# PE's order within a half, two stack copies moved to units 1 and 5, and the last block's first tile projected within the stream

### What does this kernel compute?

```python
q1, k1, q2, k2, v = (heads(x @ w.T) for w in (q1_w, k1_w, q2_w, k2_w, v_w))
attn1 = softmax(einsum('bhqd,bhkd->bhqk', q1, k1) / sqrt(32))
attn2 = softmax(einsum('bhqd,bhkd->bhqk', q2, k2) / sqrt(32))
o = einsum('bhqk,bhkd->bhqd', attn1 - lam * attn2, v)
x = layernorm(x + merge(o) @ o_w.T)
w1q, w2q, w3q = (clip(round(w / mean|w|), -1, 1) * mean|w| for w in (w1, w2, w3))
h1, h3 = x @ w1q.T, x @ w3q.T
out = layernorm(x + (silu(h1) * h3) @ w2q.T)
```

### Which lines change?

In each half PE now does the scores, then its part of a side job, then the transposes; before, the transposes stood between the scores and the side job. The stacks of heads 2 and 3 of the first block, which were copied ahead of the loop, are issued at units 1 and 5. The first of the last block's four tiles gets an output projection as a thirteenth "out" job at slot 254 (`UNITS - 2`), with residual and norm by the code of the earlier tiles; the second tile's projection takes the first one's place at unit 258. The last block's counters are renumbered for three tiles in place of four in the first norm.

```diff
 def stack_at(i, h):
+    if i == 0:
+        return (None, None, 1, 5)[h]
...
 def out_slot(t):
+    if t == NTILE:
+        return UNITS - 2
     return TILE0 - 6 if t == 0 else tile_base(t - 1) + 1
...
+    table[out_slot(NTILE)] = ("out", NTILE, None)
...
+    def l_order(ln, tt):
+        return QT - 1 + tt if ln else tt - 1
...
     def last_flip(pe, tt):
-        pe.wait_ge(l_normed, tt + 1)
+        if tt:
+            pe.wait_ge(l_normed, l_order(0, tt) + 1)
+        else:
+            pe.wait_ge(y_ok, NTILE + 1)
...
     def tensor_program(pe):
             for a in range(2):
                 if u < UNITS:
                     scores(pe, u, a)
+                side_job(pe, u - 1 + a, 1 - a)
                 if 0 <= u - LAG < UNITS:
                     flip(pe, u - LAG, a)
-                side_job(pe, u - 1 + a, 1 - a)
             if u == UNITS + 2:
-                last_project(pe, 0)
-        last_project(pe, 1)
+                last_project(pe, 1)
         last_flip(pe, 0)
         last_project(pe, 2)
...
     def normalise(act, t, ln):
-        dst = ffn.y[:, t % 2, :] if ln == 0 else ffn.fin[:]
+        dst = ffn.fin[:] if ln else tail.y[:, 0, :] if t == NTILE else ffn.y[:, t % 2, :]
...
     def vector_tail(dve):
-        last_residual(dve, 1)
-        for tt in range(QT - 1):
-            last_y_lo(dve, tt)
-            last_normalise(dve, 0, tt + 1)
-            if tt + 2 < QT:
-                last_residual(dve, tt + 2)
+        last_y_lo(dve, 0)
+        for tt in range(2, QT):
+            last_residual(dve, tt)
+            last_y_lo(dve, tt - 1)
+            last_normalise(dve, 0, tt)
         last_y_lo(dve, QT - 1)
...
             if u == UNITS + 3:
-                last_residual(dve, 0)
+                last_residual(dve, 1)
...
             if u == UNITS + 4:
-                last_normalise(dve, 0, 0)
+                last_normalise(dve, 0, 1)
...
     def sync_program(sp):
         load_stack(sp, 0, 1)
         store_job(sp, 6)
-        load_stack(sp, 0, 2)
-        load_stack(sp, 0, 3)
         load_w(sp, 6)
         for u in range(END):
...
-            for i in range(1, NSTEP):
+            for i in range(NSTEP):
                 for h in range(G):
                     if u == stack_at(i, h):
                         load_stack(sp, i, h)
...
-            for t in range(NTILE):
+            for t in range(NTILE + 1):
                 if u == out_slot(t) - 3:
                     load_tile(sp, t)
```

More of the change, by code:

```diff
@@ L612, in last_hidden @@
             else:
-                pe.wait_ge(l_step, 3 if f == 1 else 2 * QT - 1)
+                pe.wait_ge(l_step, 2 * l_order(0, 1 if f == 1 else QT - 1) + 1)
         else:
@@ L759, in normalise @@
     def normalise(act, t, ln):
-        dst = ffn.y[:, t % 2, :] if ln == 0 else ffn.fin[:]
+        dst = ffn.fin[:] if ln else tail.y[:, 0, :] if t == NTILE else ffn.y[:, t % 2, :]
         act.wait_ge(shifted[ln], t + 1)
-        if ln == 0 and t >= 2:
+        if ln == 0 and 2 <= t < NTILE:
             act.wait_ge(step[1], 2 * (t - 2) + 1)
@@ L835, in scalar_program @@
                     split_wo_hi(act, c)
-            for t in range(NTILE):
+            for t in range(NTILE + 1):
                 if u == out_slot(t) + 3:
                     normalise(act, t, 0)
-                if u == tile_base(t) + PERIOD + 4:
+                if t < NTILE and u == tile_base(t) + PERIOD + 4:
                     normalise(act, t, 1)
@@ L1011, in last_moments @@
     def last_moments(dve, ln, tt):
-        done = 2 * (QT * ln + tt)
+        done = 2 * l_order(ln, tt)
         dve.wait_ge(l_step, done + 1)
@@ L1020, in last_residual @@
         dve.wait_ge(l_res_in[tt // 2], 16)
-        dve.wait_ge(l_projected, tt + 1)
+        dve.wait_ge(l_projected, tt)
         nc.vector.tensor_tensor(tail.z[:, tt, :], psum[:, tt, :], tail.res[:, tt, :], ALU.add).then_inc(l_step, 1)
@@ L1026, in last_normalise @@
         dst = tail.z if ln else tail.y
-        dve.wait_ge(l_powed, QT * ln + tt + 1)
+        dve.wait_ge(l_powed, l_order(ln, tt) + 1)
         nc.vector.tensor_scalar(dst[:, tt, :], tail.z[:, tt, :], l_mv[:, ln, tt, 0:1], l_rstd[:, ln, tt:tt + 1], ALU.subtract,
@@ L1143, in last_power @@
     def last_power(pool, ln, tt):
-        pool.wait_ge(l_stat, QT * ln + tt + 1)
+        pool.wait_ge(l_stat, l_order(ln, tt) + 1)
         nc.gpsimd.tensor_tensor(l_mv[:, ln, tt, 1:2], l_mv[:, ln, tt, 1:2], eps[:], ALU.add).then_inc(eps_added[ln], 1)
@@ L1181, in gpsimd_program @@
                 split_w_lo(pool, w)
-        for tt in range(QT):
+        for tt in range(1, QT):
             last_power(pool, 0, tt)
@@ L1335, in store_last_tile @@
     def store_last_tile(sp, tt):
-        sp.wait_ge(l_normed, QT + tt + 1)
+        sp.wait_ge(l_normed, l_order(1, tt) + 1)
         sp.dma_start(out[T - QB + tt * P:T - QB + (tt + 1) * P, :], tail.z[:, tt, :]).then_inc(l_stored, 16)
@@ L1383, in sync_program @@
                     load_ffn_weights(sp, k)
-            for t in range(NTILE):
+            for t in range(NTILE + 1):
                 if u == out_slot(t) - 3:
                     load_tile(sp, t)
-                if u == tile_base(t) + PERIOD + 6:
+                if t < NTILE and u == tile_base(t) + PERIOD + 6:
                     store_tile(sp, t)
```

### What did one profiled run look like?

One profiled execution on the slowest core, in us unless ns is written; L12 is line 12 of the kernel. 1 busy time (PEld: TensorE's weight loads), 2 busy tenths in 40 slices (PEclk: granted clock), 3 DMA queues, 4 the chain that ended last, 5 costly groups with the idle time before them and its releaser, 6 DMA issues.

```text
span 1242.4 us, 30626 instructions
## 1 busy us (share of the span) xinstructions
PE 1181.4 (95%) x11482; PEld 945.5 (76%) x11482; DVE 1002.4 (81%) x1857; ACT 1024.3 (82%) x2009; POOL 975.0 (78%) x650
## 2 busy tenths in 40 slices
PE   8899999999999999979999999999999999999998
PEld 6788788788777778768778788787787787876753
DVE  3568888797999998779889889898898898988643
ACT  4588888867888788889899899899998998999530
POOL 2678878667878889888889889888898898899332
PEclk9899999999999999999999999999999999999999
DMA  7939987875698786773085353441563534320300
GB/s 233 250 131 236 282 224 263 237 195 154 206 282 260 221 244 188 218 212 91 19 200 127 92 128 96 123 120 36 141 153 87 129 101 118 95 73 11 107 1 34
DMA packets 129811, 189.98 MB, mean 153 GB/s; under 512 B 13120, under 2 KB 70720, under 8 KB 129280
## 3 DMA queue, kind: packets, MB, share of 16 engines
q1 hardware_dynamic: 129664, 188.02, 54.6%
HBM read 132.39 MB, written 54.39 MB: 150 GB/s over the span
## 4 chain that ended last, share of the span: by engine, by line
PE 51%; ACT 19%; DVE 11%; issue 10%; DMA 5%; SPq 4%; ACTq 0%; POOL 0%; POOLq 0%; DVEq 0%
PE psum L462 11%; PE psum L447 11%; ACT e L677 10%; PE psum L475 9%; PE psum L507 6%; ACT mixT L685 5%; DVE nmax L853 5%; PE psum L557 4%; PE psum L620 3%; PE psum L532 3%; DMA q_raw<-in_wff 2%; SPq L1254 2%; DVE q_tern L989 2%; PE psum L631 2%; PE psum L544 1%
## 5 line engine op out<-in xcount | busy, mean ns | idle before, releaser
L853 DVE TENSOR_REDUCE nmax<-psum 128x1 f32<-128x1024 f32 x512 | 623.8, 1219 | 134.8 <-PE psum L462 132.7
L677 ACT ACTIVATE e<-psum,nmax 128x1024 f32<-128x1024 f32 x512 | 582.9, 1139 | 95.8 <-DVE nmax L853 90.0
L1131 POOL TENSOR_TENSOR e<-e 128x1024 f32<-128x1024 f32 x254 | 603.4, 2376 | 21.2
L1128 POOL TENSOR_SCALAR e<-e,coef 128x1024 f32<-128x1024 f32 x254 | 284.4, 1120 | 160.3 <-DVE coef L864 157.0
L462 PE MATMUL psum<-k_st,q_st 96*128 96x512 f32 x1024 | 362.3, 435 | 31.6 <-ACT e L677 28.5
L685 ACT ACTIVATE mixT<-psum 128x512 f32<-128x512 f32 x512 | 319.3, 624 | 36.7 <-PE psum L475 33.6
L475 PEld LDWEIGHTS psum<-ident,e 128*128 128x128 f32 x2048 | 257.4, 141 | 69.7 <-issue 1.5
L475 PE MATMUL psum<-ident,e 128*128 128x128 f32 x2048 | 309.1, 273 | 0.7 <-ACT mixT L685 0.7
L462 PEld LDWEIGHTS psum<-k_st,q_st 96*128 96x128 f32 x1024 | 170.7, 192 | 77.0 <-ACT e L677 37.8
L507 PE MATMUL psum<-mixT,v_st 128*32 128x128 f32 x4096 | 138.1, 276 | 0.0
L507 PEld LDWEIGHTS psum<-mixT,v_st 128*32 128x32 f32 x4096 | 104.1, 109 | 21.6 <-issue 17.7
(11 more groups left out here) (116 smaller groups left out, 1269.9 us busy)
## 6 DMA issues: line engine op xcount, KB each, us to landing
k_st<-qk_parts SPq DMA_DIRECT2D x189, 256.0 KB, 5.1
q_st<-qk_parts SPq DMA_DIRECT2D x189, 128.0 KB, 3.0
q_raw<-in_wff SPq DMA_DIRECT2D x48, 352.0 KB, 6.0
qk_parts<-p_out_lo SPq DMA_DIRECT2D x64, 256.0 KB, 2.6
qk_parts<-p_out_hi SPq DMA_DIRECT2D x64, 256.0 KB, 3.3
p_w_raw<-in_w SPq DMA_DIRECT2D x40, 256.0 KB, 5.6
v_st<-v_rows SPq DMA_DIRECT2D x16, 512.0 KB, 5.7
w_ternary<-q_tern SPq DMA_DIRECT2D x24, 176.0 KB, 5.2
```

The lines of the kernel that those rows point to most:

```text
L677: nc.scalar.activation(e[:, n % E_RING, a, :], score_bank[a].rearrange("p b k -> p (b k)"), ACT.Exp, bias=nmax[:, a, n % 2:n % 2 + 1], acc ...
L853: nc.vector.tensor_reduce(nmax[:, a, n % 2:n % 2 + 1], score_bank[a], axis=AX.XY, op=ALU.max, negate=True).then_inc(maxed[a], 1)
L1128: nc.gpsimd.tensor_scalar(e[:, n % E_RING, 1, :], e[:, n % E_RING, 1, :], coef[:, n % SUMS:n % SUMS + 1], 1.0, ALU.mult, ALU.mult).then_in ...
L1131: nc.gpsimd.tensor_tensor(e[:, n % E_RING, 0, :], e[:, n % E_RING, 0, :], e[:, n % E_RING, 1, :], ALU.add).then_inc(blended_pool, 1)
```

### How fast was the old version?

| what | before |
|---|---|
| time, median of 3 (lowest to highest) | 1246.6 us (1246.38 to 1251.06) |
| the profiled execution's own time; its span | 1244.22 us; 1242.4 us |
| busy of the span: PE, DVE, ACT, POOL | 1181.4, 1002.4, 1024.3, 975.0 us |
| 40 to 60 us: PE busy, granted clock, DMA share | 15.82 us of 20, 0.91, 0.98 |
| 480 to 800 us: PE, DVE, ACT busy of 320 us | 306.3, 269.0, 294.0 us |
| 800 to 1130 us: PE, DVE, ACT busy of 330 us | 322.0, 287.5, 309.2 us |
| chain that ended last, by engine | PE 51%, ACT 19%, DVE 11%, issue 10% |

### What happened to the run time?

Change in run time: +3.5%.

| | before | after |
|---|---|---|
| time, median | 1248.7 us (1246.38 to 1251.06, 4 runs) | 1292.4 us (1290.01 to 1293.64, 4 runs) |
| ratio, 95% interval | | 1.035 [1.0331, 1.037] |
| span of the profiled execution | 1242.4 us | 1290.9 us |
| maximum of unit 8 starts at | 74.2 us | 69.0 us |
| from there to unit 104 | 461.7 us | 474.3 us |

The kernel is 44 us slower. The unit times are read from the trace: DVE takes two row maxima in a unit, in order, so the 512 of them mark where every unit stands; units are counted from 0. The head has become 5.2 us shorter. The stream loses all of it and 43 us more, most of that between units 104 and 248: 35.6 us, or 0.25 us in each unit.

The account below looks back on a forecast made before the run. In the attention stream PE (97% busy) and ACT (93%) feed each other, with little to spare. Terms 2 - 5 - 3 = -6 took 1246.6 to about 1240.5 us, and 1 us of clock to 1239.5; range 1226 to 1257.

Parts of the forecast that it names:

- The head: Before the stream: with two stack copies issued at units 1 and 5, weights land earlier; 5 us gained of 5.2.
- the price of the order: Attention stream: side job between scores and transposes takes some ACT slack, no work moved; 0 to 4 us lost, 2 taken.
- The second wait: Attention stream: PE stood 18.0 us for the side bank that DVE frees; no change in it was forecast.
- The rival: Attention stream: later transposes starve ACT, 78 more waits of 0.32 us, 25 us, kernel 1264 us; chance of slower 0.22.
- the 1 us that the prediction put on the clock: Head: half-speed PE clock after the stop may give another 1 us gain.
- The tail: Kernel's end: first projection moves into the stream, one of 2.82 us leaves the last chain; 3 us gained.

### Why was the prediction wrong?

**The main cause.** The kernel takes 1292.4 us in place of 1248.7 us because PE's new order puts the side job of a half, and that job's wait for its bank, ahead of the transposes that ACT must copy out before its next exponential. With the old order alone put back the kernel took 1241.8 us, so the order costs 50.5 us. With the new order kept, evacuating one half later on ACT gave back 31.6 us, freeing the side banks earlier on DVE gave back 19.2 us, and both together 45.5 us. Neither edit was tried on the old order, so a part of these gains may be more than the order's own loss.

**The step that failed: the price of the order.** The prediction said that the order moves no work, that PE's total per half stays, that ACT loses some slack, and put 2 us on it; that term measured 50.5 us. The first half of this is right: from transposes to transposes a hidden-layer half that waits for no bank took PE 1.82 us (797.46 to 799.28) and 1.85 us before (775.54 to 777.39). What was mis-sized is the slack. The transposes used to end about half a microsecond before ACT took them up (777.99 and 778.53 us), and the side job now ahead of them takes 0.9 us (798.37 to 799.28 us). So the reserve was used up and ACT waited: 132.7 us in 208 waits from 200 to 1130 us, against 24.8 us in 78. The reserve stood in the timeline before the change and was not read off.

**Why small waits add up here.** In the new order ACT and PE form a closed loop with the side job inside it: an exponential starts at 792.62 us, the scores that need its bank at 793.87, the side job at 794.44, the transposes at 795.35, their evacuation at 796.05 and the next exponential of the same half at 796.55, 3.93 us later. In the old order the transposes come right behind the scores, so that loop is shorter by the side job, 0.9 us, which runs beside it. The 48 units between 104 and 248 in which both parts of a side job are hidden layer took 4.30 us on average against 4.07 us before, and with both edits on ACT and DVE 4.08 us. ACT was 93% busy between 480 and 1130 us before, so it has hardly any time in which to catch up.

ACT took its instructions in the order of the program here, although a later one could have gone first: the row maximum of 790.19 us had ended at 791.41, but its exponential started only at 792.62, behind an evacuation for which ACT had stood idle 0.49 us. The Trainium skill, page PSUM — Partial Sum Buffer, section Engine vs sequencer instructions, calls the queues of ScalarE, VectorE and GpSimdE strict FIFO; the trace agrees for ACT by these times.

**The second wait was not in the prediction.** It listed 18 us for which PE stood before a side bank, as a sign of how the engines feed each other, but did not ask what the order does to it. A side job that starts right behind the scores reaches the wait earlier, and DVE frees the bank only after a row maximum, the reciprocals and the coefficient. The chain of the changed kernel shows it (start, us, what):

```profile
802.96 0.72 DVE nmax L865
...
804.00 0.16 DVE factors L872
...
804.27 0.43 DVE f_g_lo L961
...
804.74 1.08 PE psum L517 x32
805.83 0.59 PE psum L485 x4
```

The transposes (L485) start 1.1 us after the bank comes free, and ACT is behind them. In the old order they stand ahead of that wait. Half of the order's price does not need it: with the new order in the first half of a unit only, where no bank is waited for, the kernel took 1267.5 us.

**The rival had the right mechanism and half the price.** The prediction gave as the strongest way to the other side that later transposes starve ACT, at 78 more waits of 0.32 us, 25 us. In fact there were 130 more, and the mean rose to 0.64 us (132.7 / 208); the price was 50.5 us. It had been given the lower chance, beside the statement that PE "can still run ahead where ACT is the later one". PE could not run far, since its next scores wait for the exponential that ACT was late with: the weight loads of scores stood for it 39.7 us in 106 cases, against 25.1 us in 41.

**The head.** The prediction put 5 us on the two stack copies that no longer stand ahead of the weights. The mechanism is right: the 3.75 and 1.47 us stops are gone, and unit 8 starts 5.2 us earlier. The granted clock from 40 to 80 us, 0.91 before, is 1.00, and from 0 to 40 us it fell from 0.96 to 0.91; the 1 us that the prediction put on the clock was not told apart from the rest. The prediction took most of these 5 us to stay, and the traces do not bear this out: with the old order put back, unit 8 starts 5.3 us earlier than in the kernel before, but unit 96 only 1.0 us (503.3 and 504.3 us). The bytes did not go to an empty stretch: with the old order put back the DMA engines' share from 80 to 120 us is 0.87, where it was 0.77, and from 70 to 510 us the waits of ACT and DVE for weights in transfer are 10.5 us in place of 6.8 us. That the moved copies cause these waits was not tried.

**The tail.** The prediction put 3 us on the projection moved into the stream. The projection does leave the tail, but its residual and statistics, 1.3 us on DVE, now stand between the blends of the last two units, on the chain to the last transposes. From the last row maximum to the end it took 83.4 us with the old order put back, 1.5 us less than the 84.9 us before. The changed kernel took 85.0 us; there a projection took 3.47 us in place of 2.79 us, in a stretch (1200 to 1220 us) with a granted clock of 0.86. By the medians, head and tail together gain about the 8 us that the prediction put on them: with only the order put back the kernel took 1241.8 us against 1249.1 us, and the ratio to the kernel before is 0.994 [0.9918, 0.9963], a gain of 4.6 to 10.2 us. How this is shared between them is not settled: the profiled pair of executions differs by 0.6 us only, and in it unit 96 is 1.0 us and the tail 1.5 us earlier, which is less than 8 us.

### What carries over to other kernels?

Before an engine's program order is changed, read for each product that is made later how long it lies ready before its consumer takes it up, and compare that with the length of what is put ahead of it; here a reorder that moved no work was not free once this reserve was used up. The consumer's own order counts as well: where the next link of the loop is queued behind the delayed product, a delay of tenths of a microsecond can be paid in every round. And a job that waits for a resource should not be put ahead of work that could run during that wait.

### What did the runs show of the hardware beyond that?

Part of the loss may be TensorE's clock. The stretch from 120 to 250 us of the changed kernel (length, busy us and instructions of PE, PE's loads, DVE, ACT, POOL; granted clock, DMA share, GB/s):

```profile
120.00:250.00 130.00, 123.60 (x1081) 100.59 (x1080) 102.51 (x179) 104.49 (x198) 99.18 (x59) 0.97 0.84 245
```

The granted clock is 0.97 here and was 1.00 before, so PE spent some of the stretch at the lower of its two levels. With the old order put back it was 1.00 again, with PE no busier (123.1 us). From 250 to 800 us it was 0.99 in the changed kernel and 1.00 before. By these shares the clock took some 9 us of PE's full-speed time between 120 and 800 us, an estimate of what it can have cost there. From unit 104 to unit 248 the granted clock is 1.00 in both kernels, to two digits, and 35.6 us are lost there, so the clock is not the main cause.
